# Latent attention turned around: keys on partitions, 512 query columns past each key tile

## The edit

The loop goes over 16 groups (a batch and two heads) with 16 steps each; a step is two tiles of 128 keys against 512 query columns (two heads of 256 queries). The key tile is the stationary operand, the queries move, so the scores come out with keys on partitions and no transposes are needed. As a maximum over keys can then not be taken in a step, a separate pass (`peek`) forms the high-part scores of the next group with queries on partitions, VectorE takes their maximum, one matmul with ones turns it into a row, and a matmul over 32 rows adds its negative to each score tile. ScalarE forms the exponential twice from PSUM, once in float32 and once rounded to fp32r; VectorE forms the residue from the two; GpSimd adds the float32 ones up for the denominator. The weighted sum has the latent tile stationary and 512 columns of exponentials moving, three matmuls for each key tile, added up in PSUM over the whole group. The rotation of the queries reads its rotated half from other partitions or from another tile, so half of the widening matmuls go. In the preparation of the context the rounding moves from VectorE to ScalarE, and the keys are dealt to partitions so that the rows of one load lie together. The loop over heads is unrolled in the program. Weights of two heads are loaded at a time into shared buffers; the host arranges them in another order.

```diff
     H, KEYS, DL, QB, R = 16, 4096, 128, 384, 64
+    F32R = mybir.dt.float32r
+    QC = QB // P
+    PAIRS = H // 2
+    GROUPS = BATCH * PAIRS
+    TILES = KEYS // P
+    STEPS = TILES // 2
+    TOTAL = GROUPS * STEPS
     CH = 1024
-    NC = KEYS // CH
-    KT = CH // P
-    STEPS = NT * NC
-    QC = QB // P
-    ROT = QB // 2
-    F32R = mybir.dt.float32r
-    kv_tiles = BATCH * KEYS // P
+    QT = D // P
+    CHUNKS = QT * KEYS // CH
+    kv_tiles = BATCH * TILES
...
+            def keys_of(ap, t0):
+                return ap.rearrange("(p t) d -> p t d", p=P)[:, t0:t0 + G, :]
...
-                    dve.wait_ge(S["roped_ready"], n + 1)
-                    hi = kv_hl[:, n * G:(n + 1) * G, 0:DL]
-                    V.tensor_copy(hi, roped[i][:, :, :]).then_inc(S["hi_ready"], 1)
-                    dve.wait_ge(S["hi_ready"], n + 1)
-                    V.tensor_tensor(kv_hl[:, n * G:(n + 1) * G, DL:2 * DL], roped[i][:, :, :], hi.bitcast(F32),
-                                    ALU.subtract).then_inc(S["lo_ready"], 1)
+                    if n >= 1:
+                        residue(n - 1)
+                residue(NG - 1)
...
+                for n in range(NG):
+                    act.wait_ge(S["roped_ready"], n + 1)
+                    nc.scalar.copy(kv_hl[:, n * G:(n + 1) * G, 0:DL], roped[n % 2][:, :, :]).then_inc(S["hi_ready"], 1)
+                    if n >= 2:
+                        across(n - 2)
+                across(NG - 2)
+                across(NG - 1)
...
+            QHK, QBIG, QR, QT_, ROW = 0, 1, 3, 4, 13
+            MAX0, MAX1 = 5, 13
+            TOT, LAT, OUT0, OUT1 = 5, 7, 9, 10
...
+                def widen(G):
+                    pe.wait_ge(S["qhk_done"], G + 1)
+                    pe.wait_ge(r2_loaded, 16 * wkc_loads(G))
+                    for c, dst in enumerate((A_, B_, Gb)):
+                        for j in range(2):
+                            last = mm(dst[:, j * SEQ:(j + 1) * SEQ], r2[:, j, c * P:(c + 1) * P],
+                                      qhk[:, j * SEQ:(j + 1) * SEQ], start=True, stop=True)
+                        last.then_inc(S["qb_ps"], 1)
...
+                def peek(G, n, dst):
+                    t, c = n // (KEYS // CH), n % (KEYS // CH)
+                    for k in range(CH // D):
+                        k0 = batch(G) * KEYS + c * CH + k * D
+                        last = mm(dst[:, k * D:(k + 1) * D], qh[G % 2][:, t * P:(t + 1) * P], kvT_hi[:, k0:k0 + D],
+                                  start=True, stop=True)
+                    last.then_inc(S["max_ps"], 1)
...
+                def scores(n):
+                    G, s = n // STEPS, n % STEPS
+                    if s == 0:
+                        pe.wait_ge(S["mrow_ready"], G + 1)
+                        pe.wait_ge(S["ql_done"], G + 1)
+                    if n >= 2:
+                        pe.wait_ge(S["hi_ready"], n - 1)
+                    for j in range(2):
+                        r0 = 64 * (G % 2) + 32 * j
+                        mm(SC[n % 2][:, j, :], part[r0:r0 + 32, :], mrow[r0:r0 + 32, :], start=True, stop=False)
+                    for j in range(2):
+                        k0 = batch(G) * KEYS + (2 * s + j) * P
+                        hi_t, lo_t = kvT_hi[:, k0:k0 + P], kvT_lo[:, k0:k0 + P]
+                        mm(SC[n % 2][:, j, :], hi_t, qh[G % 2][:, :], start=False, stop=False)
+                        mm(SC[n % 2][:, j, :], lo_t, qh[G % 2][:, :], start=False, stop=False)
+                        last = mm(SC[n % 2][:, j, :], hi_t, ql[G % 2][:, :], start=False, stop=True)
+                    last.then_inc(S["s_ps"], 1)
+                def weighted(n):
+                    G, s = n // STEPS, n % STEPS
+                    pe.wait_ge(S["lo_ready"], n + 1)
+                    if s == 0 and G:
+                        pe.wait_ge(S["cx_copied"], G)
+                    for j in range(2):
+                        tile = batch(G) * TILES + 2 * s + j
+                        first, end = s == 0 and j == 0, s == STEPS - 1 and j == 1
+                        mm(AV[:, :], kv_hl[:, tile, 0:DL], hi[n % 2][:, j, :], start=first, stop=False)
+                        mm(AV[:, :], kv_hl[:, tile, DL:2 * DL], hi[n % 2][:, j, :], start=False, stop=False)
+                        last = mm(AV[:, :], kv_hl[:, tile, 0:DL], lo[n % 2][:, j, :], start=False, stop=end)
+                    last.then_inc(S["av_ps"], 1)
...
+                for n in range(TOTAL):
+                    G, s = n // STEPS, n % STEPS
+                    ahead, behind = G + 1 < GROUPS, G >= 1
+                    if n + 1 < TOTAL:
+                        scores(n + 1)
+                    if ahead:
+                        if s == QHK:
+                            project(G + 1)
+                        elif s == QBIG:
+                            widen(G + 1)
+                        elif s == QR:
+                            narrow(G + 1)
+                        elif s == QT_:
+                            absorb(G + 1)
+                        elif MAX0 <= s < MAX1:
+                            k = 2 * (s - MAX0)
+                            if k == 0:
+                                pe.wait_ge(S["qh_done"], G + 2)
+                            else:
+                                pe.wait_ge(S["max_done"], CHUNKS * (G + 1) + k)
+                            peek(G + 1, k, MX)
+                    if behind:
+                        if s == TOT:
+                            if ahead:
+                                pe.wait_ge(S["ql_done"], G + 2)
+                            sums(G - 1)
+                        elif s == LAT:
+                            latent(G - 1)
+                        elif s == OUT0:
+                            out(G - 1, 0)
+                        elif s == OUT1:
+                            out(G - 1, 1)
+                    if ahead and s == ROW:
+                        if behind:
+                            pe.wait_ge(S["added"], 2 * G)
+                        spread_max(G + 1)
+                    weighted(n)
+                    if ahead and MAX0 <= s < MAX1:
+                        k = 2 * (s - MAX0) + 1
+                        pe.wait_ge(S["max_done"], CHUNKS * (G + 1) + k)
+                        peek(G + 1, k, MX)
...
+                def exps(n):
+                    act.wait_ge(S["s_ps"], n + 1)
+                    if n >= 2:
+                        act.wait_ge(S["lo_ready"], n - 1)
+                        act.wait_ge(S["summed"], n - 1)
+                    X(e[n % 2][:, :, :], SC[n % 2], ACT.Exp).then_inc(S["e_ready"], 1)
+                    if n >= 2:
+                        act.wait_ge(S["av_ps"], n - 1)
+                    X(hi[n % 2][:, :, :], SC[n % 2], ACT.Exp).then_inc(S["hi_ready"], 1)
...
+            @block.gpsimd
+            def _(pool):
+                pool.memset(part[:, :].bitcast(F32), 1.0 / 32).then_inc(S["part_set"], 1)
+                adds = 0
+                for n in range(TOTAL):
+                    G, s = n // STEPS, n % STEPS
+                    a = acc[G % 2][:, :]
+                    pool.wait_ge(S["e_ready"], n + 1)
+                    if s == 0:
+                        if G >= 2:
+                            pool.wait_ge(S["tot_ps"], G - 1)
+                        nc.gpsimd.tensor_tensor(a, e[n % 2][:, 0, :], e[n % 2][:, 1, :], ALU.add)\
+                          .then_inc(S["summed"], 1)
+                    else:
+                        pool.wait_ge(S["summed"], n)
+                        nc.gpsimd.tensor_tensor(a, a, e[n % 2][:, 0, :], ALU.add).then_inc(S["summing"], 1)
+                        adds += 1
+                        pool.wait_ge(S["summing"], adds)
+                        nc.gpsimd.tensor_tensor(a, a, e[n % 2][:, 1, :], ALU.add).then_inc(S["summed"], 1)
...
+                def rope(G):
+                    r0 = ROPE * G
+                    def mul(dst, src, t, c):
+                        V.tensor_tensor(per_head(dst), per_head(src), table(t, c), ALU.mult).then_inc(S["rope"], 1)
+                    if G:
+                        dve.wait_ge(S["row_ps"], G)
+                    dve.wait_ge(S["qb_ps"], QC * G + 1)
+                    mul(qb[0], A_[:, :], cosq, 0)
+                    dve.wait_ge(S["qb_ps"], QC * G + 2)
+                    mul(qb[1], B_[:, :], cosq, 1)
+                    dve.wait_ge(S["rope"], r0 + 2)
+                    mul(B_[:, :], B_[:, :], sinq, 0)
+                    mul(A_[:, :], A_[:, :], sinq, 1)
+                    dve.wait_ge(S["qb_ps"], QC * G + 3)
+                    mul(qb[2], Gb[:, :], cosq, 2)
+                    dve.wait_ge(S["rope"], r0 + 5)
+                    V.tensor_tensor(qb[0], qb[0], B_[:, :], ALU.add).then_inc(S["rope"], 1)
+                    V.tensor_tensor(qb[1], qb[1], A_[:, :], ALU.add).then_inc(S["rope"], 1)
+                    dve.wait_ge(S["rope"], r0 + 7)
+                    low, high = slice(0, P // 2), slice(P // 2, P)
```

(255 more changed lines are left out.)

332 lines of the change are left out of this document (120 added, 212 removed).

## The program it belongs to

```python
def _L1_xattn_ref(hidden_q, kv_c, Wq, w_kc_q, w_kc_kv, W_qr, W_kr, Wo):
    ...
    q_hk = (hidden_q @ Wq.T).reshape(Bv, Sv, H, K)
    q_big = jnp.einsum('bshk,hkq->bshq', q_hk, w_kc_q)
    q_big = _apply_rope(q_big, sin_q[None, :, None, :], cos_q[None, :, None, :])
    kv_r = _apply_rope(kv_c, sin_k[None], cos_k[None])
    q_r = jnp.einsum('bshq,hqr->bhsr', q_big, W_qr)
    k_r = jnp.einsum('bld,hdr->bhlr', kv_r, W_kr)
    scores = jnp.einsum('bhsr,bhlr->bhsl', q_r, k_r)
    attn = jax.nn.softmax(scores, axis=-1)
    ctx_c = jnp.einsum('bhsl,bld->bhsd', attn, kv_r)
    ctx_lat = jnp.einsum('bhsd,hkd->bhsk', ctx_c, w_kc_kv)
    ctx = ctx_lat.transpose(0, 2, 1, 3).reshape(Bv, Sv, H * K)
    return ctx @ Wo.T
```

## Where the time went without the edit

| | |
|---|---|
| time, median of 3 (lowest to highest) | 3287.03 us (3275.73 to 3287.61) |
| the profiled execution: its span | 3277.4 us |
| busy in the span: TensorE | 2855.4 us (87%) |
| busy in the span: VectorE, ScalarE, GpSimd | 1931.8, 1111.0, 239.0 us |
| 2400 to 2500 us (in the loop over heads), busy: TensorE, VectorE, ScalarE, GpSimd | 98.25, 71.99, 47.21, 0.00 us |
| granted TensorE clock, 2400 to 2500 us | 1.00 of full speed |

### Profiler output for the unedited kernel

How to read it: one execution, slowest core, us unless ns; L and a number is a source line. 1 busy time by engine, 2 the same in 40 slices (tenths; PEclk the granted TensorE clock), 3 DMA queues, 4 the chain that set the end, 5 groups by cost and what they waited for, 6 DMA issues and landing times. The chain is left out here.

```text
span 3277.4 us, 46650 instructions
## 1 busy us (share of the span) xinstructions
PE 2855.4 (87%) x15960; PEld 2143.5 (65%) x15964; DVE 1931.8 (59%) x4034; ACT 1111.0 (34%) x2208; POOL 239.0 (7%) x240
## 2 busy tenths in 40 slices
PE   7979999999885999943799999999999999997956
PEld 4747777777743555522478777777777877783733
DVE  3645566565414333337477777777777777771767
ACT  3412222222100222212244444444444444451532
POOL 0010111111001111143000000000000000000002
PEclk9889899999777999975799999999999999998878
DMA  1020000000004899964100000000000000004000
GB/s 48 0 68 26 26 26 27 26 27 26 13 0 127 260 286 289 287 185 117 32 14 13 8 12 12 12 12 12 12 12 12 12 12 6 10 5 160 0 7 13
DMA packets 95229, 185.19 MB, mean 57 GB/s; under 512 B 27680, under 2 KB 42144, under 8 KB 94624
## 3 DMA queue, kind: packets, MB, share of 16 engines
q1 hardware_dynamic: 87424, 158.74, 16.0%
q0 software_dynamic: 7712, 25.17, 2.2%
HBM read 165.01 MB, written 18.88 MB: 56 GB/s over the span
## 5 line engine op out<-in xcount | busy, mean ns | idle before, releaser
L2163 PE MATMUL psum<-la_kv_hl,lh_ph 128*128 128x256 f32 x2048 | 555.5, 361 | 0.8 <-DVE lh_acc L2347 0.8
L2267 ACT CAST lh_ph<-psum 128x512 fp32r<-128x512 f32 x512 | 275.0, 589 | 575.6 <-PE psum L2150 575.6
L2165 PE MATMUL psum<-la_kv_hl,lh_pl 128*128 128x128 f32 x2048 | 455.6, 222 | 0.0
L2163 PEld LDWEIGHTS psum<-la_kv_hl,lh_ph 128*128 128x128 f32 x2048 | 385.7, 188 | 60.3 <-issue 48.0
L2165 PEld LDWEIGHTS psum<-la_kv_hl,lh_pl 128*128 128x128 f32 x2048 | 392.0, 191 | 35.9 <-issue 35.9
L2377 DVE TENSOR_TENSOR lh_pl<-psum,lh_ph 128x512 fp32r<-128x512 f32 x512 | 329.2, 685 | 26.9 <-DVE lh_nm L2324 3.2
L2253 ACT ACTIVATE lh_e<-psum,lh_nm 128x1024 f32<-128x1024 f32 x256 | 283.1, 1106 | 64.3 <-DVE lh_nm L2328 64.3
L2150 PE MATMUL psum<-g_ident,lh_e 128*128 128x128 f32 x2048 | 266.8, 273 | 28.1 <-ACT lh_e L2253 28.1
L2321 DVE TENSOR_REDUCE lh_nmc<-psum 128x1 f32<-128x1024 f32 x192 | 235.2, 1225 | 81.0 <-PE psum L2139 69.3
L2150 PEld LDWEIGHTS psum<-g_ident,lh_e 128*128 128x128 f32 x2048 | 236.4, 141 | 66.6 <-DVE lh_pl L2377 32.3
L2137 PE MATMUL psum<-la_kvT_hi,lh_qh 128*128 128x512 f32 x512 | 226.3, 442 | 1.5 <-DVE lh_ql L2314 1.5
(11 more groups left out here) (371 smaller groups left out, 4944.0 us busy)
## 6 DMA issues: line engine op xcount, KB each, us to landing
moe_gu<-in_L_ffn_gate_up SPq DMA_DIRECT2D x64, 768.0 KB, 5.5
moe_wd<-in_L_ffn_w_down SPq DMA_DIRECT2D x64, 384.0 KB, 6.2
dn_w<-in_L_attn_W_heads SPq DMA_DIRECT2D x16, 1024.0 KB, 5.2
y_rows<-moe_y SPq DMA_DIRECT2D x64, 256.0 KB, 6.5
lh_wkc<-in_L_xattn_w_kc_q SPq DMA_DIRECT2D x16, 288.0 KB, 2.9
kv_raw<-in_ctx SPq DMA_DIRECT2D x16, 256.0 KB, 3.0
lh_wq<-in_L_xattn_Wq SPq DMA_DIRECT2D x16, 256.0 KB, 2.6
lh_wo<-in_L_xattn_Wo SPq DMA_DIRECT2D x16, 256.0 KB, 2.6
```

Of the source, the lines that this page charges most:

```text
L2163: mm(AV[:, 0:2 * DL], ph[s % 2][:, kk, :], kv_hl[:, tile, :], start=(kk == 0), stop=(kk == KT - 1), skip_group_check=True)
L2165: last = mm(AV[:, 0:DL], pl[s % 2][:, kk, :], kv_hl[:, tile, 0:DL], start=False, stop=(kk == KT - 1), skip_group_check=True)
L2267: nc.scalar.copy(ph[s % 2][:, j * (KT // 2):(j + 1) * (KT // 2), :], T[j][:, :, :])\
```

## Measured

New time over old: 1.0234, so slower.

The changed kernel took 3365.39 us (median of 4, 3359.55 to 3371.54) against 3287.32 us before: a ratio of 1.0234 with a 95% interval of 1.0211 to 1.0256. It is 78 us slower; 28 us had been forecast.

A forecast was written before the change was run, and what follows sets the result against it. TensorE was taken as the limit: 8 us a group gained, 9 us of waits, so 16 us more over 16 groups; with 20 us exposed at the start and 8 back, about 28 us more: 3315 us, range 3215 to 3400.

The forecast's parts named there:

- Direction: Whole kernel: chances were slower 0.54, same 0.15, faster 0.31.
- The gain on TensorE: Attention loop: TensorE's work per group falls from 83 to 75 us, a gain of 8 us if it never waits more.
- The sum: Loop: waits of 9 us a group make it 84 us, or 16 us more over 16 groups.
- The rotation: Query rotation on VectorE: ten passes of 0.7 us in one piece hold the next residue back by 3.5 us.
- The reciprocal: Reciprocal over 512 columns for the denominators: no measured row, may cost several us more.
- The clock: TensorE in the loop: counted at full clock, with no term for time at a lower clock.
- The chain: Exponential, second exponential and residue: about 4 us with handovers, against 3.3 us of other TensorE work in steps without extras.
- The extra pass in ping-pong: Eight steps with the next group's maximum pass: a single PSUM buffer loses some 0.4 us in each.
- GpSimd: Denominator sums: GpSimd's two adds of up to 1.4 us fit into a step.
- The start: Before the loop: first group's maximum pass exposed, 20 us; the preparation gives some 8 us back.

## Looking back

### Why the prediction missed the size

The main cause of the measured outcome: in nearly every group (a batch and two heads, 16 steps) of the changed kernel two long pieces of VectorE work, the ten passes of the query rotation and the reciprocal of the denominators, stand ahead of what TensorE needs next. They cost some 10 us of its 90. With the next residue (the exponential minus its rounded part, which the weighted sum needs) moved into the rotation and a copy in place of the reciprocal, the kernel took 3210.3 us instead of 3365.4; with the reciprocal kept but done in four pieces, 3215.6 us, 2.2% (1.9 to 2.5) below the kernel before the change. So the turned-around attention itself is faster by some 70 us, and the two pieces turn that into a loss of 78.

- **Direction.** Slower was forecast as the likeliest, and it is slower; 28 us were forecast and 78 us measured, inside the range of 3215 to 3400 us.
- **The gain on TensorE** was put at 8 us a group, its work falling from 83 to 75 us: 128 us over 16 groups. This is the step that failed. TensorE is busy in the loop for 1315 us before, and for 1255 us at full clock in the changed kernel without the two pieces: 60 us less. From one head to the next it took 85.5 us before, with TensorE busy for 83.7; a group without the two pieces took 80.4 us, with TensorE busy for 79.9, where 75 were forecast. A part is seen in the trace: the two matmuls over 32 rows and the change to and from them make a block of scores 2.02 us long (2163.34, where the next matmul was due, to 2165.36) where eight matmuls at 0.23 us make 1.84; 0.18 us in each of 16 steps is 2.9 us a group. The eight steps with the extra pass add some 2 us (see below). The rest was not taken apart further.
- **The sum.** For the loop 128 us of gain and 16 x 9 = 144 us of waits were forecast, 16 us more in all. Measured are 60 us of gain, 74 us more idle time (28 to 101) and 56 us more of busy time (1255 to 1311) that go with the half clock: 70 us more. That the waits and the clock together, 130 us, came out near the 144 is luck, as the next items show: 56 us of it are a loss that was not in the sum, and the waits for the chain and for the extra pass, which were in it, show no idle time.
- **The rotation** was said to hold the next residue back by 3.5 us. The trace shows a wait of 3.54 us. What was left out is what comes after: in the group looked at 2.84 us at 1.2 GHz, 1.4 us lost. With the residue moved alone the kernel took 3275.0 us, 90 us less: this one position was worth 6 us in each of 15 groups.
- **The reciprocal** was named as without a row and left at "several us". Of the 9 us for all waits of a group, 3.5 were for the rotation and 8 x 0.4 = 3.2 for the extra pass, which leaves 2.3 us for the reciprocal and the chain of exponentials together. It takes 3.35 us, five times a product of the same 512 columns (0.69 us), and it stood between two maxima that share one buffer: 1.69 and 1.12 us of waits and, in the group looked at, 5.46 us at half clock. With a copy in its place alone the kernel took 3291.9 us, 73 us less, or 5 us in each of 15 groups. The Trainium skill (VectorE: DVE Perf Modes, "First, the fixed hardware budget") says that the reciprocal is an iterative divide with a repeat count of 8. The trace agrees that it is far dearer than one pass: 3.35 us for 512 columns and 0.947 us for 128, or 6.3 ns for each further column, against 1.2 ns a column in the maximum (1.223 us for 1024).
- **The clock** was not in the sum at all: it was taken as full, since the kernel before kept TensorE busy. The changed kernel's loop ran at a mean of 0.96. Without the two pieces the same matmuls take 56 us less of busy time, at 1.00, and the idle time falls by 93 us, from 101 to 8: together the 150 us by which the loop gets shorter.
- **The chain** of exponential, second exponential and residue was put at about 4 us against 3.3 us of other TensorE work in a step without extras. TensorE did not wait for it there: such a step takes 3.42 us (2234.65 to 2238.07 in the changed kernel) with no idle time, and the thirty waits for the residue are those behind the rotation and behind the reciprocal. The scores of the next step are issued ahead of the weighted sum of this one, so the chain has that time as well.
- **The extra pass in ping-pong** was put at 0.4 us lost in each of eight steps, through its single buffer. A step with it and no other product lasts 4.58 us in the changed kernel (2203.76 to 2208.34) where its 18 matmuls at 0.23 us make 4.14: 0.4 us, of which 0.18 are the change to 32 rows and back. The size is about right, the mechanism is not: TensorE waits for that buffer only behind the reciprocal (the fourteen waits). The rest stands mostly at the first matmul of the weighted sum, which starts at 2206.28, right behind the end of the residue (2205.01 + 1.22 = 2206.23) and 0.14 us after it was due; such a delay is hidden in the busy time, as the matmul before it still drains.
- **GpSimd** was said to fit into a step, and it does: with a third of its work gone the loop took 1413.5 us against 1412.9. It does stretch the residue: 1.22 us where it is idle, 1.48 us on average. The Trainium skill (GPSIMD Engine Reference, "1. Specifications") says that GpSimd shares its SBUF interfaces with VectorE and contends with VectorE instructions that have two SBUF inputs. The residue is one of those, and the trace agrees, up to 1.94 us for the residue behind the reciprocal.
- **The start.** 20 us were forecast for the first group's exposed maximum pass and 8 us back from the preparation. The pass lasts 18 us (1591.8 to 1610.1), the first query product starts 3.5 us earlier (1568.9 against 1572.4), and the loop begins 14 us later than before, where 12 were forecast. The part behind the loop, 4 us longer, was not in the sum.

### What to carry to other kernels

When an engine off the critical path feeds the one that is on it, look not at its busy share but at the longest run of its queue that stands ahead of the next hand-over: VectorE was busy for 61% of the loop here, and moving one instruction behind the fourth of ten passes was worth 90 us. Cut long single instructions into pieces and put each where the other engine has work in hand, even if the pieces cost more in sum (3.8 us instead of 3.35). Price a stall of TensorE with the time at half clock that follows it: here 56 us for 93 us of waiting. And do not price the small matmuls of a rewritten step like full ones: the two over 32 rows took 2.9 us of the 8 us that a group was to gain.

### What the runs showed of the hardware that was not expected

- The half clock after a wait depends on more than that wait. Behind the reciprocal's 1.69 and 1.12 us TensorE ran at 0.50 for 5.46 us in one group of the changed kernel. With the rotation's wait taken away it still fell behind them in 12 of 14 groups, for some 3.4 us, and held in two. In the changed kernel itself one group has all three waits and a mean clock of 1.00, another with the same waits 0.94. What decides between them is not shown.

```profile
1703.56:1790.91 87.35, 80.53 (x317) 53.43 (x316) 55.82 (x49) 34.10 (x38) 45.02 (x31) 1.00 0.07 22
1879.55:1970.79 91.24, 84.42 (x318) 55.93 (x317) 55.78 (x49) 34.11 (x38) 45.00 (x31) 0.94 0.07 21
```

- A reciprocal over 512 columns costs 3.35 us, one over 128 columns 0.947 us.
- Two matmuls over 32 rows, on different rows of the array, save nothing here, though their records cover the same 0.49 us. The timeline of TensorE in the changed kernel at one such place:

```profile
2163.11 0.40 PE L2250 MATMUL psum<-lh_lo,la_kv_hl 128*128 128x512 f32 x1
2163.44 0.49 PE L2231 MATMUL psum<-lh_mrow,lh_part 32*128 32x512 f32 x2
2163.86 0.50 PE L2235 MATMUL psum<-lh_qh,la_kvT_hi 128*128 128x512 f32 x1
2164.20 0.40 PE L2236 MATMUL psum<-lh_qh,la_kvT_lo 128*128 128x512 f32 x1
```

  The pair gives way to the next matmul after 0.42 us, nearly the 0.46 us that two full ones take, and the starts ahead of it and behind the next are 0.33 and 0.34 us apart instead of 0.23.
